# A block of selective scans and experts: the second pair's front placed ahead of the first pair's token norm, and 39 expert tiles

### What is the reference?

```python
xz = x @ in_proj_w.T                       # of the normed x
xh, z = jnp.split(xz, 2, axis=-1)
xc = silu(conv3x3_depthwise(xh) + conv_b)
xs = [xc, xc transposed, and both reversed]         # 4 directions
x_dbl = jnp.einsum('bkdl,kcd->bkcl', xs, x_proj_w)  # dts, Bs, Cs
dts = softplus(jnp.einsum('bkrl,kdr->bkdl', dts, dt_projs_w) + dt_projs_b)
h = h * exp(d_t * A) + d_t * u_t * B_t ; y_t = h . C_t   # scan over 1024 positions, 16 states
y = layernorm(sum of the 4 directions) * silu(z)
x = x + y @ out_proj_w.T
# experts, one for each token
t = layernorm(x); e = argmax(t @ Wg.T + bg)
x = x + (silu(t @ W1[e].T) * (t @ W2[e].T)) @ W3[e].T
```

### Which lines change?

The second pair's input projection, convolution and SiLU become functions that every engine calls right behind the first pair's gating by z, ahead of its output projection, token norm and gates. The weights of the second pair's next stage are loaded earlier too. The first pair's normed token rows get a place of their own in memory, since the place they had is now written by the second pair's SiLU. The number of expert tiles falls from 40 to 39, and the loops over tiles leave what doesn't divide to unrolled steps behind them.

```diff
 TOK = NB * L
 TILES = TOK // P
-NT = TILES + NE
+NT = TILES + NE - 1
 PW = WW + 2
 IN_ARENA = 5
...
@@ -171,9 +171,11 @@
         std = carve(L)
         route_at = top[0]
         z2 = xc
-        tn = [arena[:, xc_at + i * DM:xc_at + (i + 1) * DM] for i in range(4)]
-        tnT = [arena[:, xc_at + (4 + i) * DM:xc_at + (5 + i) * DM].rearrange("p (k m) -> p k m", k=KC)
-               for i in range(2)]
+        tn, tnT = [], []
+        for at in (GL, xc_at):
+            tn.append([arena[:, at + i * DM:at + (i + 1) * DM] for i in range(4)])
+            tnT.append([arena[:, at + (4 + i) * DM:at + (5 + i) * DM].rearrange("p (k m) -> p k m", k=KC)
+                        for i in range(2)])
 
         top[0] = 0
...
@@ -308,12 +310,13 @@
                              (bg[:, :], b_gate.partition_broadcast(P))):
                 sp.dma_start(dst, src).then_inc(s_const, 16)
 
-            for p in range(PAIRS):
-
-                if p:
-                    sp.wait_ge(s_ops, 16 * p)
+            def load_weights():
                 sp.dma_start(wxd, w_xd).then_inc(s_wprep, 16)
                 sp.dma_start(wdt[0:64], w_dt).then_inc(s_wprep, 16)
+
+            for p in range(PAIRS):
+                if p == 0:
+                    load_weights()
                 sp.wait_ge(s_z, 6 * (p + 1))
                 if p:
...
@@ -401,6 +404,10 @@
 
                 x_again(0)
                 x_again(1)
+                if p + 1 < PAIRS:
+                    sp.wait_ge(s_yz, 2 * (p + 1))
+                    sp.wait_ge(s_yzp, 2 * (p + 1))
+                    load_weights()
                 if p + 1 == PAIRS:
                     sp.wait_ge(s_var2, 2 * PAIRS)
...
@@ -598,12 +600,18 @@
                     z_out(q)
                     product(4 + q)
                     if q == 2:
-                        if p:
-                            a.wait_ge(s_gps, 16 * p)
                         silu(0)
                 z_out(5)
                 silu(1)
                 silu(BY_POOL)
+
+            for p in range(PAIRS):
+                if p == 0:
+                    for b in range(2):
+                        norm_std(0, b)
+                if p == 0:
+                    xT_out(0, range(12))
+                    front(0)
                 a.preload_act_table_set("natural_log_exp_and_others")
                 def b_columns(i):
                     c, cols = ND * p + i, bank[0].rearrange("p (t b n) -> p t b n", t=TT, b=4)[:, :, 0:2, :]
...
@@ -768,6 +776,7 @@
                                      scale=lng[:, j:j + 1]).then_inc(s_yg, 1)
                 if p + 1 < PAIRS:
                     xT_out(p + 1, range(8, 12))
+                    front(p + 1)
                 for g in range(GROUPS + 1):
                     if g:
                         for q in range(4 * g - 4, 4 * g):
...
@@ -959,6 +975,8 @@
                 v.wait_ge(s_zld, 16 * (p + 1))
                 times_z(0)
                 times_z(1)
+                if p + 1 < PAIRS:
+                    convolve(p + 1)
                 for b in range(2):
                     v.wait_ge(s_xr[b], 16 * (p + 1))
                 v.wait_ge(s_yz, 2 * (p + 1))
...
@@ -1109,31 +1131,13 @@
             pe.wait_ge(s_vset, 1)
             pe.wait_ge(s_ident, 16)
 
-            def rows_of_x(p):
-                for q in range(12):
-                    b, k, h = q // (2 * KC), q // 2 % KC, q % 2
-                    pe.wait_ge(s_xn, p * 16 + b * TT + 4 * h + 4)
-                    if q >= 2:
-                        pe.wait_ge(s_xT, p * 12 + q - 1)
-                    for t in range(4):
-                        ins = pe.transpose(bank[q % 2][:, t * P:(t + 1) * P],
-                                           xin[p][b][:, h * 4 + t, k * P:(k + 1) * P], ident[:, :])
-                    ins.then_inc(s_xTps, 1)
-
-            for p in range(PAIRS):
-
-                if p:
-                    pe.wait_ge(s_tT, 16 * p)
-                else:
-                    rows_of_x(0)
+            def in_projection(p):
                 pe.wait_ge(s_xT, p * 12 + 12)
                 pe.wait_ge(s_win, p * 16 + 16)
                 if p == 0:
                     pe.wait_ge(s_const, 16 * N_CONST)
-                if p:
-                    pe.wait_ge(s_gate, p)
-
-
+                else:
+                    pe.wait_ge(s_std2, 2 * p)
                 for g in range(12):
                     j, h = g // 2, g % 2
                     if j < CG:
...
+                                           xin[p][b][:, h * 4 + t, k * P:(k + 1) * P], ident[:, :])
+                    ins.then_inc(s_xTps, 1)
+
+            for p in range(PAIRS):
+
+                if p == 0:
+                    rows_of_x(0)
+                    in_projection(0)
+                else:
+                    pe.wait_ge(s_tT, 16 * p)
+                    pe.wait_ge(s_gate, p)
 
                 pe.wait_ge(s_wprep, 32 * (p + 1))
                 def xd_rows(i, halves):
...
@@ -1288,7 +1312,9 @@
                 if p + 1 < PAIRS:
                     pe.wait_ge(s_yc, 2 * p + 2)
                     rows_of_x(p + 1)
-                    pe.wait_ge(s_xT, 12 * (p + 2))
+                    in_projection(p + 1)
+                    pe.wait_ge(s_z, 6 * (p + 2))
+                    pe.wait_ge(s_xc, CG * (p + 1) + 1)
 
                 def project(q):
 
...
@@ -1325,6 +1351,8 @@
                         pe.wait_ge(s_yz, 2 * p + g // 2 + 1)
                         pe.wait_ge(s_yzp, 2 * p + g // 2 + 1)
                         project(4 * g)
+                        if g == 0 and p + 1 < PAIRS:
+                            pe.wait_ge(s_xc, CG * (p + 1) + 2)
                         project(4 * g + 2)
                     if g:
                         for q in range(4 * g - 4, 4 * g):
...
@@ -1411,12 +1439,14 @@
             fetch_expert(1, 1)
             tile_step(1, 1)
             tile_step(2, 0)
-            with pe.Fori(0, (NT - 4) // 2) as i:
+            rounds = (NT - 4) // 2
+            with pe.Fori(0, rounds) as i:
                 tile_step(i * 2 + 3, 1)
                 tile_step(i * 2 + 4, 0)
-            tile_step(NT - 1, 1, more=False)
-            hidden_T(NT - 1, 1)
-            down(NT - 1, 1, expert(1))
+            for n in range(2 * rounds + 3, NT):
+                tile_step(n, n % 2, more=n + 1 < NT)
+            hidden_T(NT - 1, (NT - 1) % 2)
+            down(NT - 1, (NT - 1) % 2, expert((NT - 1) % 2))
 
 
 # ---- launch: weights are laid out for the partitions, nothing is computed ----
```

More of the change, by code:

```diff
@@ L514, in store_rows @@
                     load_rows(k, move[:, k, 1:2])
-            with g.Fori(0, NT // 4 - 1) as i:
+            rounds = (NT - 4) // 4
+            with g.Fori(0, rounds) as i:
                 for w in range(4):
                     store_rows(i * 4 + w, w, True)
-            for w in range(4):
-                store_rows(NT - 4 + w, w, False)
+            for n in range(4 * rounds, NT):
+                store_rows(n, n % 4, n < NT - 4)
             for u in range(2):
-                g.wait_ge(s_yst[u], 16 * (NT // 2))
+                g.wait_ge(s_yst[u], 16 * ((NT + 1 - u) // 2))
         @block.scalar
@@ L544, in xT_out, with front @@
                     a.activation(xnT[b][:, k, h * HALF:(h + 1) * HALF], bank[q % 2], ACT.Copy).then_inc(s_xT, 1)
-            for p in range(PAIRS):
[L547 to L551, removed]
+            def front(p):
                 def xh_out(q):
@@ L777, in _ @@
                                 a.wait_ge(s_gps, n - 1)
-                            a.activation(tnT[q % 2], bank[q % 2][:, 0:KC * P].rearrange("p (k m) -> p k m", k=KC),
+                            a.activation(tnT[p][q % 2], bank[q % 2][:, 0:KC * P].rearrange("p (k m) -> p k m", k=KC),
                                          ACT.Copy).then_inc(s_tT, 1)
@@ L796, in _ @@
             a.preload_act_table(ACT.Silu)
-            with a.Fori(0, NT // 2 - 1) as i:
+            rounds = (NT - 2) // 2
+            with a.Fori(0, rounds) as i:
                 for u in range(2):
@@ L801, in _ @@
                     xsT_out(n + 2, u)
-            silu(NT - 2, 0)
-            silu(NT - 1, 1)
+            for n in range(2 * rounds, NT):
+                silu(n, n % 2)
+                if n + 2 < NT:
+                    xsT_out(n + 2, n % 2)
         @block.vector
@@ L838, in norm_rows, with convolve @@
                                     ALU.subtract, ALU.mult).then_inc(s_xn, 1)
+            def convolve(p):
+                for j in range(CG - 1):
+                    v.wait_ge(s_xh, p * 6 + (2 if j == 0 else 6))
+                    dst = ACC[j].rearrange("p (h w) -> p h w", w=WW)
+                    for t in range(9):
+                        src = pad[:, j, t // 3:t // 3 + HH, t % 3:t % 3 + WW]
+                        if t == 0:
+                            own(v.tensor_scalar(dst, src, cw[:, j, 0:1], cb[:, j:j + 1], ALU.mult, ALU.add))
+                        else:
```

(41 more changed lines are left out.)

### What does the profiler show before the change?

The page is one execution under the profiler, slowest core; times in us unless marked ns, Lnnn a source line. Parts: engine busy times, 40 slices in busy tenths (PEclk is TensorE's granted clock), DMA queues, the critical chain, the costliest instruction groups (busy, mean ns, idle before and its releaser), DMA issues.

```text
span 1897.4 us, 17753 instructions
## 1 busy us (share of the span) xinstructions
PE 1552.7 (82%) x5004; PEld 767.2 (40%) x5005; DVE 1463.4 (77%) x1570; ACT 1081.1 (57%) x1960; POOL 1306.8 (69%) x501
## 2 busy tenths in 40 slices
PE   5866878877888887986687788888888749999997
PEld 2323433433443434532343343344333335555554
DVE  6588999998999997657999999999996752323232
ACT  3777777876777754377777787777774211111110
POOL 1458999998999981145899999999996122222221
PEclk9877999998999998887799999999998869999999
DMA  3184435426434320218443543443432661111110
GB/s 120 45 300 171 131 113 172 137 97 211 133 96 144 106 98 29 77 57 301 163 132 106 172 139 97 136 146 104 132 104 97 224 236 35 43 45 47 50 50 14
DMA packets 107360, 228.15 MB, mean 120 GB/s; under 512 B 18302, under 2 KB 31137, under 8 KB 103440
## 3 DMA queue, kind: packets, MB, share of 16 engines
q1 hardware_dynamic: 102160, 213.02, 34.2%
q0 software_dynamic: 5120, 14.21, 2.4%
HBM read 184.13 MB, written 44.60 MB: 121 GB/s over the span
## 4 chain that ended last, share of the span: by engine, by line
PE 35%; DVE 26%; POOL 18%; issue 14%; ACT 4%; DMA 2%; SPq 1%; DVEq 0%; POOLq 0%; ACTq 0%
DVE arena L921 17%; POOL arena L472 16%; PE psum L1372 10%; PE psum L1391 5%; DVE arena L897 4%; PE psum L1146 3%; PE psum L1223 3%; PE psum L1196 3%; POOL arena L457 2%; PE psum L1300 1%; PE psum L1249 1%; PE psum L1319 1%; DMA arena<-bc_dram 1%; PE psum L1158 1%; PE psum L1382 1%
## 5 line engine op out<-in xcount | busy, mean ns | idle before, releaser
L472 POOL TENSOR_TENSOR arena<-arena 128x1536 f32<-128x1536 f32 x256 | 876.1, 3460 | 23.7 <-ACT arena L707 15.8
L1223 PE MATMUL psum<-arena,ident 128*128 128x512 f32 x1536 | 743.0, 620 | 72.7 <-POOL arena L472 72.7
L921 DVE TENSOR_TENSOR_SCAN arena<-psum,arena 128x512 f32<-128x512 f32 x528 | 615.0, 1233 | 0.0
L698 ACT ACTIVATE psum<-arena 128x512 f32<-128x512 f32 x528 | 364.2, 690 | 264.3 <-DVE arena L921 254.3
L1223 PEld LDWEIGHTS psum<-arena,ident 128*128 128x128 f32 x1536 | 283.0, 198 | 386.8 <-issue 258.9
L921 DVE TENSOR_TENSOR_SCAN arena<-arena,psum 128x512 f32<-128x512 f32 x240 | 288.5, 1240 | 20.0 <-PE psum L1249 15.3
L1249 PE MATMUL psum<-ident,arena 128*128 128x128 f32 x960 | 152.9, 287 | 141.2 <-DVE arena L921 141.2
L675 ACT ACTIVATE arena<-arena 128x192 f32<-128x192 f32 x640 | 234.7, 440 | 0.0
L1249 PEld LDWEIGHTS psum<-ident,arena 128*128 128x128 f32 x960 | 117.7, 146 | 271.2 <-issue 132.9
L457 POOL TENSOR_TENSOR arena<-arena 128x1536 f32<-128x1536 f32 x64 | 221.1, 3454 | 4.0 <-issue 4.0
L897 DVE TENSOR_TENSOR arena<-psum,arena 128x1536 f32<-128x1536 f32 x112 | 194.4, 1736 | 21.1 <-ACT psum L683 12.2
(11 more groups left out here) (160 smaller groups left out, 1478.7 us busy)
## 6 DMA issues: line engine op xcount, KB each, us to landing
arena<-bc_dram SPq DMA_DIRECT2D x864, 128.0 KB, 3.0
step_dram<-arena SPq DMA_DIRECT2D x16, 1536.0 KB, 8.1
arena<-step_dram SPq DMA_DIRECT2D x32, 768.0 KB, 7.9
arena<-in_x SPq DMA_DIRECT2D x8, 1536.0 KB, 9.3
arena<-in_w SPq DMA_DIRECT2D x6, 1876.0 KB, 10.7
t_dram<-arena SPq DMA_DIRECT2D x16, 386.0 KB, 3.8
arena<-in_w SPq DMA_DIRECT2D x4, 1536.0 KB, 13.4
z_dram<-arena SPq DMA_DIRECT2D x2, 1536.0 KB, 5.2
```

The costliest lines, as they stand in the source:

```text
L472: g.tensor_tensor(x, x, Cs[c % C_RING][:, None, :].to_broadcast([P, CG, HALF]), ALU.mult)\
L698: a.activation(dA[e % 2], steps[g % 2][0][:, j, :], ACT.Exp, scale=A[:, KORDER[kk], j, n:n + 1]).then_inc(s_dA, 1)
L921: v.tensor_tensor_scan(x, decay, given, 0.0 if first else state[:, n, j:j + 1], ALU.mult, ALU.add).then_inc(s_scan, 1)
L1223: ins = pe.matmul(bank[j], ident[:, :], X3[c % RING][:, j, :], start=False, stop=(n == NS - 1), skip_group_check=True)
```

### What were the times without the change?

| | |
|---|---|
| time, median of 3 runs | 1898.98 us (1898.94 to 1900.81) |
| time of the profiled execution | 1899.25 us |
| its span | 1897.4 us |
| PE busy | 1552.7 us (82%) |
| DVE busy | 1463.4 us (77%) |
| POOL busy | 1306.8 us (69%) |
| ACT busy | 1081.1 us (57%) |

### What did the forecast say?

TensorE was taken to set the time almost alone between the pairs and in the expert stage. Minus 8.1 us for the tile and about minus 1 us for the swap led to 1889.8 us, range 1885.5 to 1892.5.

### Did it help?

About level: a run takes 0.47% less time than it did.

| | before | after |
|---|---|---|
| time, median of 5 runs each | 1900.81 us (1898.94 to 1905.48) | 1890.16 us (1886.73 to 1891.21) |
| ratio | | 0.9953, 95% interval 0.9934 to 0.9972 |
| span of the profiled execution | 1897.4 us | 1889.4 us |

The ratio stands for 8.9 us of 1900.81, with an interval of 5.3 to 12.5 us.

What follows compares the result with a forecast made beforehand.

Steps and rivals of the forecast that it cites:

- the swap: Between the pairs, second pair's input projection moved ahead of first pair's output projection, token norm and gates: about minus 1 us.
- the fortieth tile: Expert stage, a TensorE chain of 8.07 us per tile: dropping one tile saves 8.1 us, surely on the path.
- the same work in another order: Between the pairs: TensorE's work is not shortened, only reordered, with 32.85 us of projection now first.
- waiting for the last z eviction: Between the second pair's input projection and the token norm and gates: a new TensorE wait of 0.6 us.
- The convolution and the SiLU: Second pair's work between the pairs: hidden under 42.6 us of token norm and gates; before, all but 8.1 us was hidden.
- the low rate only moves from one stage to the next: Slow TensorE matmuls after transposes and thin gates: loss shifts to input projection and the twelve matmuls; even within 2 us.
- The twelve matmuls behind the gates: Ahead of the first step-size matmul: 5.61 us, formerly inside the 8.1 us tail, now unable to start before the gate.
- the forecast gain of 0.6 us: Tail before the first step-size matmul: 8.1 us replaced by 5.61 us of matmuls and about 1.3 us eviction, net of new wait.
- The forecast's way to the slower side: Second pair's input projection stays at the low rate throughout: 32.85 us becomes 59, total near 1916 us; slower given chance 0.02.

### Why was the prediction right about the whole and wrong about the swap?

The main cause of the measured gain of 8.9 us (5.3 to 12.5) is the fortieth tile: one step of the expert chain, which stays on TensorE but for some short waits, is 8.07 us, and the stretch from the first to the last W1 and W2 matmul fell from 317.3 to 309.4 us. With one tile fewer and the old order kept, the second pair's front behind the first pair's gates, the kernel came to 0.9940 (0.9914 to 0.9966) of the time before, 11.4 us (6.4 to 16.3). The prediction had this term at 8.1 us, and it held.

That the swap gives TensorE the same work in another order held too. The projection took 33.8 us where it had taken 32.85, and 0.7 us of waiting for the last z eviction followed, where 0.6 was forecast. The convolution and the SiLU hid as forecast.

The forecast that the low rate only moves from one stage to the next, and that this is even, held in its first half. The first projection matmuls now run at the low level in place of the first output projection matmuls. The twelve matmuls behind the gates took 7.2 us, where the forecast had 5.6. So the tail, the last part ahead of the first step-size matmul, is 8.1 us with them as it was 8.2 us behind the projection before, and the forecast gain of 0.6 us there did not appear. It was not even, though. From the first output projection matmul to the first matmul behind the gates it took 38.9 us in the first profile of the kernel after and 41.7 in the second, against 42.6 before and 46.1 with one tile fewer in the old order; these times depend on where the granted clock happens to fall among thin matmuls, and no sure gain can be read from them.

The step that failed is the term "the swap: about minus 1 us", because the sum ended at the first step-size matmul and took what follows as unchanged. In the old order TensorE sat idle for 2.56 us there, while ScalarE finished the SiLU, loaded a table and evicted; the granted clock, which had been 1.00 over the twelve matmuls ahead of that, was 0.51 for the next 10.4 us, the 1.2 GHz level. In the new order the idle time is 0.87 us, the clock is 1.00 in the 15 us behind it, the 2.4 GHz level, and the stage to the first scan is 76.8 us instead of 80.65. With the old order and nothing but extra matmuls in this idle time it was 76.75 us, which shows that the clock is the cause: the stage's first run of matmuls, which has no gap, took 13.4 us in the kernel before and 8.4 us both with the new order and with the idle time filled, and 1.1 to 1.2 us of the difference are lost again later in the stage. The Trainium skill, page "TensorE: Matmul & The Clock Gate", section "What's actually happening", says that the throttled state is the default and that activity releases it. This trace agrees: the level is low behind the 2.56 us of idle time, and stays high where TensorE had work or waited 0.87 us.

So the swap is worth 3.8 us by its stage and 3.6 us (0.2 to 7.0) by the time of the new order with 40 tiles, not 1. The tile and the stage together make 11.9 us by the profiles. The two measurements of the full change, 8.9 us (5.3 to 12.5) and 10.1 us (6.3 to 13.9), hold that sum, but both lie below it; in the first profile of the kernel after the scan stages were 7 us longer, which the second didn't repeat, and that the timed runs fall short by such scatter alone is not shown. That the median of 1890.16 us came so near the forecast 1889.8 is in part luck: the swap's term was 2.8 us too small, the medians lie 10.65 us apart where 9.2 was forecast, and the kernel before timed 1.8 us longer in the larger sample than in its first three runs.

The forecast's way to the slower side, the projection at the low rate throughout, did not happen: the clock was at 0.50 for the first 5.3 us of it and at 1.00 from there on, and all of it took 33.8 us. Its price of 59 us was no exact doubling either, as twice 32.85 us is 65.7; an estimate from the measured 5.3 us at half speed and 28.5 at full speed is 62 us.

### What carries over to other kernels?

A reordering of work that leaves the busiest engine's total alone can still pay, through the holes that it closes: look at what rate TensorE has behind each hole, not only at the hole. Carry the sum to the end of the stage behind the change, where matmul durations of one shape differ by a factor of two. And before a difference of a few us is put down to a change, see how much the untouched stages vary: here one scan stage differed by more than 3 us from profile to profile.

### What had not been expected of the hardware

A wait of 2.56 us cost more behind it than itself: 10.4 us at a clock of 0.51, 5.0 us more for the matmuls there, and a stage 3.8 us longer. A hole of nearly this length did not act at once elsewhere: later in the same stage of the kernel after, TensorE sat idle for 2.51 us up to 841.80, the clock was 1.00 until 844.2 and 0.61 from there to 853.0. So the length of one hole does not tell by itself where the level falls, and the new order avoids one fall and not all of them. The level also fell with TensorE hardly idle: with one tile fewer in the old order, four matmuls of 128x384 took 2.81 us at a clock of 0.52 right behind 3.6 us of thin transposes and gates in which TensorE was busy for 3.35 us, where the same four take 1.56 us at full speed. In the kernel before, with the same order, the level did not fall at that place, so part of that time is not set by the program alone.
